# Reordering the work ahead of step 0 in a fused fast-weight and local-attention kernel

### What is the reference?

```python
x = L0_attn_x                                   # (1, 2048, 128)
# first block: an online update of a 128x128 matrix W, one token after the other
def step(W, inp):
    xt, vt = inp                                # xt: normed token, vt = Wkv[128:] xt + bkv
    y = xt @ W.T
    gW = (2.0 / (b * d)) * ((y - vt).T @ xt)
    return (W - eta * gW, y)
x = x + _layernorm(ys)
# second block: six layers of windowed attention and feed-forward, on _layernorm(x)
for i in range(6):
    x_ = attn_layer(shift_tokens(x_), ...) + x_  # 16 heads of 64, windows of 32 tokens
    x_ = ffn_layer(shift_tokens(x_), ...) + x_   # norm, 128 -> 2*341, gelu gate, 341 -> 128
x = x + _layernorm(x_)
```

### What was edited?

TensorE no longer waits for the constants as its first act (`targets` keeps its own wait). ScalarE runs a small activation, into a tile written later, before its first real one. VectorE prepares `coef` after the statistics of all four groups instead of after the second. The chain products of the tiles 0 to 3 are issued earlier among the updates and applications, and the last application goes between the two merges. The two norms of unit 0 are computed by VectorE as (x - mean) * rstd in place of ScalarE's scale and bias, and GpSimd leaves out the two small operations that made the bias. VectorE's last round of corner copies is interleaved with the chain.

```diff
@@ tensor
-            wait(pe, s_const, 16 * NCONST)
...
             apply_x(0)
             apply_v(0)
+            chain_w(0)
             update(ROUNDS - 1, 2)
+            chain_d(0)
             update(ROUNDS - 1, 3)
-            chain_w(0)
+            chain_w(1)
+            chain_d(1)
             apply_x(1)
+            chain_w(2)
             apply_v(1)
-            chain_d(0)
+            chain_d(2)
             apply_x(2)
-            chain_w(1)
+            chain_w(3)
             apply_v(2)
-            chain_d(1)
-            apply_x(3)
-            chain_w(2)
-            apply_v(3)
-            chain_d(2)
+            chain_d(3)
             pe.wait_ge(mw_ready, 32)
             merge((0, 1), 0)
-            chain_w(3)
+            apply_x(3)
+            apply_v(3)
             merge((2, 3), 0)
-            chain_d(3)
             wait(pe, s_lmask, 1)
             wait(pe, s_uz, 1)
             features(0)
@@ vector
-                if g == 1:
-                    dve.wait_ge(s_level, 32)
-                    v.tensor_scalar(coef[:, 0:1], eta_bc[:, :], 2.0 / P, None, ALU.mult).then_inc(s_cv, 1)
...
+            dve.wait_ge(s_level, 32)
+            v.tensor_scalar(coef[:, 0:1], eta_bc[:, :], 2.0 / P, None, ALU.mult).then_inc(s_cv, 1)
...
-            for r in range(ROUNDS):
+            for r in range(ROUNDS - 1):
...
-                    else:
-                        v.tensor_scalar(c_inv[LO, g, :, HI], blocks[g][LO, 1], -1.0, None, ALU.mult).then_inc(a_m, 1)
...
+            def corner(g):
+
+                dve.wait_ge(a_U, 4 * ROUNDS - 4 + g + 1)
+                v.tensor_scalar(c_inv[LO, g, :, HI], blocks[g][LO, 1], -1.0, None, ALU.mult).then_inc(a_m, 1)
...
+            def normal_first(j):
+
+                t0, size = UNITS[0]
+                dve.wait_ge(l_nmr[j], 1)
+                for k in range(size):
+                    last = v.tensor_scalar(x0T[:, t0 + k, :], (x0T, xmid)[j][:, t0 + k, :], lmv[:, j, k, 0:1], lrstd[:, j, k:k + 1],
+                                           ALU.subtract, ALU.mult)
+                last.then_inc(l_done[j], 1)
+
+            corner(0)
+            corner(1)
             chain_u(0)
+            corner(2)
             chain_W(0)
+            corner(3)
             chain_u(1)
             chain_W(1)
             result(0)
             chain_u(2)
             chain_W(2)
+            normal_first(0)
+            total(0)
             chain_u(3)
             chain_W(3)
-            total(0)
+            normal_first(1)
             result(1)
@@ scalar
             wait(act, s_cv, 1)
+            nc.scalar.activation(nmr[:, :], eps[:, :], ACT.Identity)
...
-            for g in range(GROUPS):
+            def applied(g):
...
+            applied(0)
+            applied(1)
+            applied(2)
             merged(0)
-            layer_norm(0, 0)
             merged(1)
+            applied(3)
             merged(2)
             merged(3)
-            layer_norm(0, 1)
             featured(0)
@@ gpsimd, layer_norm(u, j)
+                if u == 0:
+                    var = lmv[:, j, 0:size, 1:2].rearrange("p k o -> p (k o)")
+                    g_.tensor_tensor(lvare[:, j, 0:size], var, eps[:, 0:size], ALU.add).then_inc(l_rs[j], 1)
+                    pool.wait_ge(l_rs[j], 1)
+                    g_.tensor_tensor(lrstd[:, j, 0:size], lvare[:, j, 0:size], neg_half[:, 0:size], ALU.pow).then_inc(l_nmr[j], 1)
+                    return
```

More of the change, by code:

```diff
@@ L738, in _ @@
                 last.then_inc(a_mv, 1)
-                if g == 1:
-                    dve.wait_ge(s_level, 32)
-                    v.tensor_scalar(coef[:, 0:1], eta_bc[:, :], 2.0 / P, None, ALU.mult).then_inc(s_cv, 1)
-                    dve.wait_ge(s_cv, 2)
-                    v.tensor_scalar(coef[:, 1:2], coef[:, 0:1], -1.0, None, ALU.mult).then_inc(s_cv, 1)
-                    dve.wait_ge(s_cv, 3)
+            dve.wait_ge(s_level, 32)
+            v.tensor_scalar(coef[:, 0:1], eta_bc[:, :], 2.0 / P, None, ALU.mult).then_inc(s_cv, 1)
+            dve.wait_ge(s_cv, 2)
+            v.tensor_scalar(coef[:, 1:2], coef[:, 0:1], -1.0, None, ALU.mult).then_inc(s_cv, 1)
+            dve.wait_ge(s_cv, 3)
             for g in range(GROUPS):
@@ L1358, in layer_norm @@
                 pool.wait_ge(l_mv[j], u + 1)
+                if u == 0:
[4 more added lines that the diff above has]
+                    return
                 wait(pool, l_done[j], u)
                 roots(lmv[:, j, 0:size, :], size, lvare[:, j, 0:size], lrstd[:, j, 0:size], lmrs[:, j, 0:size],
-                      lnmr[:, j, 0:size], l_rs[j], 3 * u).then_inc(l_nmr[j], 1)
+                      lnmr[:, j, 0:size], l_rs[j], 3 * u - 2).then_inc(l_nmr[j], 1)
             for g in range(GROUPS):
```

### What did one profiled run look like?

One profiled execution on the slowest core, in us unless ns is written; L12 is line 12 of the kernel. 1 busy time (PEld: TensorE's weight loads), 2 busy tenths in 40 slices (PEclk: granted clock), 3 DMA queues, 4 the chain that ended last, 5 costly groups with the idle time before them and its releaser, 6 DMA issues.

```text
span 1496.8 us, 74811 instructions
## 1 busy us (share of the span) xinstructions
PE 1440.0 (96%) x32908; PEld 784.6 (52%) x32908; DVE 1328.0 (89%) x1791; ACT 1164.2 (78%) x2291; POOL 1211.2 (81%) x1051
## 2 busy tenths in 40 slices
PE   7967999999999999999999999999999999999996
PEld 6823545545555545555555555555555555555553
DVE  5469999989999989999999999989999999999975
ACT  4337788878888888788888888888888888888882
POOL 6158999878888888888988888878888888888951
PEclk9969999999999999999999999999999999999999
DMA  5000000020000020000020000020000000000001
GB/s 208 16 16 30 4 10 11 3 66 10 4 20 15 3 66 11 3 12 22 4 67 11 4 10 25 4 66 11 3 11 24 3 10 11 3 11 25 3 11 30
DMA packets 24260, 32.67 MB, mean 22 GB/s; under 512 B 2323, under 2 KB 21120, under 8 KB 23040
## 3 DMA queue, kind: packets, MB, share of 16 engines
q1 hardware_dynamic: 23936, 27.88, 5.8%
HBM read 20.80 MB, written 1.05 MB: 15 GB/s over the span
## 4 chain that ended last, share of the span: by engine, by line
PE 90%; DVE 5%; issue 2%; POOL 2%; ACT 1%; DMA 0%; SPq 0%; POOLq 0%; DVEq 0%; ACTq 0%
PE psq L272 22%; PE ring L294 21%; PE ring L324 11%; PE pss L313 10%; PE ring L282 9%; PE ring L338 8%; PE ring L348 4%; PE ring L371 1%; DVE qa L873 1%; PE ring L407 1%; DVE qb L889 1%; DVE qb L1008 0%; DVE mx L1030 0%; POOL qa L1432 0%; POOL pr L1437 0%
## 5 line engine op out<-in xcount | busy, mean ns | idle before, releaser
L294 PE MATMUL ring<-mh,x0S 128*32 128x512 f32 x3072 | 408.0, 595 | 0.0
L272 PE MATMUL psq<-wqk,x0S 128*32 128x512 f32 x3072 | 393.6, 610 | 6.4 <-ACT sq L1256 5.3
L1396 POOL TENSOR_TENSOR qa<-qa,qb 128x1024 f32<-128x1024 f32 x96 | 229.2, 2387 | 6.3 <-DVE qb L1008 6.3
L1455 POOL TENSOR_TENSOR qa<-qa,qb 128x1024 f32<-128x1024 f32 x96 | 228.6, 2381 | 0.0
L324 PEld LDWEIGHTS ring<-u,pT 128*32 128x32 f32 x6144 | 170.3, 110 | 61.8 <-issue 57.4
L1437 POOL TENSOR_TENSOR pr<-pr,rden 128x1024 f32<-128x1024 f32 x96 | 183.9, 1915 | 13.8 <-DVE rden L908 13.8
L324 PE MATMUL ring<-u,pT 128*32 128x128 f32 x6144 | 190.5, 273 | 2.2 <-ACT uT L1241 1.8
L272 PEld LDWEIGHTS psq<-wqk,x0S 128*32 128x32 f32 x3072 | 93.4, 111 | 183.1 <-issue 166.8
L1416 POOL TENSOR_TENSOR qa<-qa,rn 128x1024 f32<-128x1024 f32 x96 | 182.7, 1903 | 0.2
L1432 POOL TENSOR_TENSOR qa<-qa,rn 128x1024 f32<-128x1024 f32 x96 | 182.8, 1904 | 0.0
L313 PEld LDWEIGHTS pss<-kT,qT 64*32 64x32 f32 x12288 | 134.6, 105 | 91.5 <-issue 83.9
(11 more groups left out here) (181 smaller groups left out, 2727.3 us busy)
## 6 DMA issues: line engine op xcount, KB each, us to landing
wqk<-in_wqk SPq DMA_DIRECT2D x6, 1024.0 KB, 8.5
mvT<-in_mvT SPq DMA_DIRECT2D x6, 512.0 KB
wo<-in_wo SPq DMA_DIRECT2D x6, 512.0 KB
xf<-x SPq DMA_DIRECT2D x23, 128.0 KB
xf<-x SPq DMA_DIRECT2D x23, 127.0 KB
rope<-in_rope SPq DMA_DIRECT2D x1, 2048.0 KB, 10.5
w<-in_w SPq DMA_DIRECT2D x6, 341.0 KB, 3.0
xmid<-in_x SPq DMA_DIRECT2D x4, 256.0 KB, 4.1
```

The source lines that it names most:

```text
L272: last = mm(psq[WIN * w:WIN * w + WIN, 512 * (n % 2):512 * (n % 2) + 512], x0S[:, tile * P + WIN * w:tile * P + WIN * w + WIN], wqk[:, l % ...
L294: last = mm(bank[WIN * g:WIN * g + WIN, :], x0S[:, tile * P + WIN * w:tile * P + WIN * w + WIN], mh[:, l % 2, g, :, :].rearrange("p j n -> ...
L1396: g_.tensor_tensor(qa[:, t % 2, 1024:2048], qa[:, t % 2, 1024:2048], qb[:, 1024:2048], ALU.add).then_inc(sum_k, 1)
L1455: g_.tensor_tensor(qa[:, t % 2, 0:1024], qa[:, t % 2, 0:1024], qb[:, 0:1024], ALU.add).then_inc(sum_q, 1)
```

### How long did it take before?

| what | value |
|---|---|
| time, median of 3 | 1496.99 us (1495.5 to 1497.69) |
| profiled execution | 1498.63 us, span 1496.8 us |
| PE busy | 1440.0 us (96%) |
| DVE busy | 1328.0 us (89%) |
| ACT busy | 1164.2 us (78%) |
| POOL busy | 1211.2 us (81%) |

### What happened to the run time?

The edit hardly moved the run time (-0.35%).

| | before | after |
|---|---|---|
| time, median | 1496.52 us (1492.52 to 1498.22, 8 runs) | 1490.51 us (1488.74 to 1493.86, 8 runs) |
| ratio, 95% interval | | 0.9965 (0.9951 to 0.9978) |
| span of the profiled execution | 1496.8 us | 1489.3 us |
| median forecast | | 1492.2 us (1488.5 to 1495.8) |

The change is 6.0 us faster by the medians; the ratio's interval corresponds to a gain of 3.3 to 7.3 us, with 5.2 us at its middle.

The account below looks back on a forecast made before the run. ScalarE's evictions were taken to gate the first Gram matrices, and a serial chain the stretch before step 0. 1.3 + 3.5 = 4.8 us off 1496.99 gave about 1492.2 us, range 1488.5 to 1495.8.

Parts of the forecast that it names:

- the start: At the applications' data: ScalarE's table load hidden behind the input transfer, TensorE's wait for constants dropped, about 1.3 us gained.
- the gap's term: Before step 0: chain started among the applications closes TensorE's 4.4 us idle ahead of the feature transposes, about 3.5 us gained.
- exposed handoffs: Between chain_w and chain_d before step 0: handoffs of a few tenths left exposed, 0.6 us together, taken off the gain.
- ScalarE's copies: Before step 0: copies of the merged blocks now directly ahead of the feature copies, giving back some 0.3 us.
- The way to the other side: Up to step 0: uncovered short chain waits halve TensorE's granted clock, about 1501 us; chance 0.05 of slower by over 0.2%.

### Why was the prediction right, and which of its steps missed?

The forecast was 4.8 us: 1.3 from the start and 3.5 from closing TensorE's idle gap ahead of step 0. Measured were 6.0 us. With 14 spare matmuls at TensorE's start in both kernels, which took a stop of TensorE near 305 us out of both traces, the change was worth 4.9 us (1493.97 to 1489.07). The time came out in the range, but not by the terms of the sum alone: the gap's term was too high, nothing of the start's is left in the traces at the first application, and what the sum didn't have made up for both.

**The main cause: the gap ahead of the feature transposes.** This was right. Before, TensorE stood idle 4.4 us while both norms of the first two tiles ran one after the other behind the last chain product. With chain products issued among the applications that wait is gone. With only the new order and VectorE's norms, and the start as before, the kernel took 1490.87 us, 0.9961 of before (0.9948 to 0.9974), the same as the whole change at 0.9965. From the first application to the first projection it is 16.75 us in all three profiles of kernels with the new order and VectorE's norms, and 19.64 us in the old order at the same clock. It is mainly the order: with the norms alone moved to VectorE the time was 1.0001 of before; with the new order and ScalarE's norms 0.9966 (0.9946 to 0.9986). In the traces the new order with ScalarE's norms takes 17.65 us from application to projection, less the half clock that it met, so the order gives 1.99 of the 2.89 us and VectorE's shorter norms 0.90 within it.

**The size of that term was somewhat too high.** The forecast took 4.4 less 0.6 for exposed handoffs less 0.3 for ScalarE's copies; the traces show 2.89 in place of 3.5. The handoffs cost about 1.1: application to transposes fell from 18.15 (the old order at the full clock, in the kernel with only the new start) to 14.89 us, 3.26 of the 4.4. Of this cost, 0.39 and 0.48 us are TensorE's waits for VectorE's subtraction. The 0.3 us of ScalarE's copies was about right: transposes to projection is 1.86 in place of 1.49 us.

**The start was over-counted.** I took the table load of 1.28 us as gained in full, on the step that ScalarE's own work gates the first Gram matrices. With the load gone ScalarE waits for the second group's coefficients instead, 0.23 us in one profile and 1.10 in another where the input landed later. The gain in the traces is 0.92 and 0 us at that place, and the start alone measured 0.9992 (0.9983 to 1.0), about 1.2 us, with an interval of 0 to 2.5 that doesn't rule out the forecast 1.3. In the traces nothing of it is left at the first application: with the new start alone it begins at 57.42 us, against 57.36 before, and with the old start and the new order at 56.41, against 56.63 with both. What the Trainium skill's page "ScalarE: Activation LUTs", section "What ACT_TABLE_LOAD costs", gives for the load, about 1283 ns, agrees with the 1.28 us of both traces; the load was hidden, and the wait for the second group's coefficients took its place.

**What the sum did not have, and where it had luck: the clock and stops elsewhere.** In the profile of before the granted clock is half for the first two applications (0.86 over 50 to 60 us), 1.56 us that the profile of after doesn't pay. This isn't the change's doing: the old order with the new start had the full clock there, and the new order with ScalarE's norms had the half clock. A second thing is near 305 us: TensorE stops for 2.10 us at issue (waiting for nothing that the profile shows) during the weight load of the next layer in the kernel before, and the projection behind it takes 3.62 in place of 1.92 us; after, it stops 0.51 and 1.4 us, and the lead grows there from 4.91 to 6.36 us. Both vary between kernels that should not differ there. A third is further on: with the spare matmuls in both kernels the lead is 3.03 us at the first projection and 3.05 at the first of VectorE's 96 max reductions, but 6.01 at the last. So 3 us of it come ahead of step 0, 2.89 of them by the shorter path, and 3 come later, where the sum had nothing; no run shows whether these belong to the new order or to the place of the instructions in TensorE's stream. That the medians lie 6.0 us apart, near the forecast 4.8, is in this part luck.

**The way to the other side did not come.** It was that short waits would pull the clock to one half up to step 0, for 1501 us. The granted clock after is 1.00 from 50 to 70 us and 0.93 from 70 to 80.

**A rival that failed: the filled gap's clock.** The first projection takes 3.17 us in the kernel before, behind the gap, and 1.92 us after. I took these 1.25 us for a second gain. But from the start of that projection to VectorE's first max reduction over the scores it is 53.97 us before and 54.05 after; the gain was not kept. What took it was not traced. And with the gap filled by spare matmuls up to its last 1.30 us the projection still took 3.24 us.

**The stop near 305 us.** It was gone from the trace with 14 matmuls put where TensorE was idle anyway, which made the kernel before 3.0 us faster (0.9979, 0.9967 to 0.999), with no other instruction touched. From this I infer that it hangs on which instructions stand at the weight load, perhaps on fetching them while the DMA engines are busy. That is not shown. In the trace of before one packet of the queue for instructions is under way from 306.40 to 307.49 us, within the stop (306.38 to 308.48), and TensorE goes on 0.99 us behind its end; with the spare matmuls in the gap such a packet is under way from 306.30 to 307.33 without a stop; and a stop of 0.94 us just before 110.19 us falls where the DMA engines are busy only 0.01. The Trainium skill's page "Runtime: NRT & Kernel Launch", section "Instruction fetch mechanics", states that each engine's instruction memory is refilled in blocks of 256 instructions over a DMA queue, at a cost that is mostly hidden. The trace agrees on the size: 260 packets with 4.26 MB on that queue, for TensorE's 65816 matmuls and weight loads, are about 253 of these to a packet. The 2.10 us stop, if it is such a refill, is a case here where it is not hidden.

### What carries over to other kernels?

Where an engine idles behind the end of a serial chain, ask whether the chain can start among independent work rather than whether its last links can be made faster: here the order gave most of the time, and the faster norms gave none alone and some behind the order. When one cost is taken off a start-up path, look for what lands just behind it before counting it in full. Where variants differ by a few tenths of a per cent, compare them also with a few spare instructions put in both at a harmless place, because 14 matmuls that compute nothing moved the time here by 3.0 us, half as much as the change.

### What did the runs show that was not expected?

Fourteen spare matmuls of 128x128 took 3.0 us off the kernel when put at TensorE's start and 3.2 us when put in a gap before step 0. In both traces a stop of 2.10 us at issue near 305 us and the half clock behind it are gone; 3.93 and 3.80 us are gained there, each in one profiled execution. The stop fell inside a run of independent score matmuls. All six profiles of kernels without spare matmuls had it: before (2.1), the new start alone (1.6 and 0.9), the new order with the old start (2.1), the new order with ScalarE's norms (2.1), VectorE's norms in the old order (1.6 and 0.6) and the changed kernel (0.5 and 1.4); none of the three kernels with spare matmuls had it. It is not the only one: behind step 0 the stops of 0.3 us and more add up to 5.5 to 6.9 us in those six profiles and to 2.2 to 4.1 in the three.

The kernel before with the matmuls at its start also reached the first application at 55.74 in place of 57.36 us. Its first inverse products began at 18.76 in place of 19.49, so 0.73 of the 1.62 us arose ahead of them, where its first two batches of 32 Gram products took 1.15 us each in place of 1.98 and 1.52, at a granted clock of 1.00 in both traces. The rest arose in the rounds between. The cause of either part stays open.
